# A gated cross-attention block with long convolutions and a feed-forward layer: stacks in three places, normalization one tile further ahead, weights fetched through ACT's queue

## The chip, the cores and the metric

The kernel runs on one core of a Trainium2 chip. Times are device microseconds of that core; lower is better. A core has TensorE (PE, matmuls; "PEld" is its weight load), VectorE (DVE), ScalarE (ACT), GpSimd (POOL) and SyncE (SP), which here only issues transfers. Each engine works through its own instructions in order and waits on semaphores. SP and ACT can both issue DMA transfers.

## The reference

The input x is 16 batches of 128 channels (16 groups h of 8 heads) of length 256. With `c` the context, both `k` and `bias` small inputs:

```
kv  = v[:, :, :, None, :] * c[:, :, None, :, :]      # v = layernorm(x); 8 x 8 products of heads in each group
y   = causal convolution of kv with k[h] (by FFT) + kv * bias
x   = x + tanh(g_xattn) * einsum('bhijl,bhil->bhjl', y, c)
g, u = x_n @ gate_w.T * gate_s, x_n @ up_w.T * up_s  # x_n = layernorm(x), 704 inner columns
x   = x + tanh(g_ffn) * ((silu(g) * u) @ down_w.T) * down_s
```

## The kernel before

A tile h (0 to 15) is one group h for all batches: 128 rows (batch and head) by 256 columns. The work is a pipeline over steps k = 0 to 19, in which each engine has its own hand-written order, and engines meet only at semaphores.

**Attention, tile k in step k.** The context c and the normalized v are split into a high and a low part (`c_high`, `v_high` on ACT, `c_low`, `v_low` on POOL), and SP copies these parts into "stacks" (`stack_c`, `stack_v`: four transfers of 128 KB each), so that a 32-row matmul gives the full product. PE's `scores(h, w)` then computes, in three waves w = 0, 1, 2, the products v with c into `g_ps`, which has one copy only. Each wave is emptied by two engines: `mask_most` on DVE (three quarters, times the Toeplitz matrix of k) and `take_quarter` on ACT (the last quarter, to `Gs`; POOL's `mask_quarter` multiplies it later). The next wave's matmuls wait for both. `mix(h, 0)` and `mix(h, 1)` on PE contract the masked waves with c; they run in step h + 1, between the waves of the next tile. `sum_skip` on PE and `skip_terms` on POOL make the bias term from `times_bias` on ACT (`vb`).

**Inputs.** `load(h)` on SP fetches a tile in two parts: `load_xc` (x and c, one transfer) and `load_rest` (c transposed, the Toeplitz matrix, and the bias as a transfer of 2 KB). `times_bias(h)` waits for both transfers of `load_rest(h)` (`rest_loaded`).

**Normalization.** `statistics1` on DVE, `inverse_std1` on POOL, then `center1` and `normalize1` on ACT, all for tile k + 2 in step k. The first tiles (`EARLY`) are normalized ahead of the steps by DVE (`early_normalize1`).

**Feed-forward, by pairs of tiles.** After `residual1`, `statistics2`, `inverse_std2` (POOL), `center2` and `normalize2`, PE transposes (`turn_x`), ACT and DVE split the result (`xT_high`, `xT_low`), and PE runs six units of gate and up projections (`unit`), whose results go through `silu` on ACT and `times_up` on DVE; `down` is the last projection. The first pair's units 0 to 3 are in step 3, units 4 and 5 in step 4.

**Weights.** `wgu` (1408 KB) and `wd` (704 KB) with its scale `wd_s` are fetched by SP between the first tiles. ACT copies `wgu` to `wgu_hi` at the end of step 1, DVE computes `wgu_lo` (`gate_up_low`) and scales `wd` at the end of step 2, all in one piece.

Of the kernel before, what the change touches and what calls it, by code (L numbers as in the profile page):

```python
# [9 lines left out]
INTER = 704  # L10
# [18 lines left out]
SLOTS = 5  # L29
# [3 lines left out]
EARLY = 2  # L33
# [25 lines left out]
def landed(h):  # L59

    return 16 * STACK * (h // 2 + 1)
# [26 lines left out]
def flamingo(nc, packed, scalars, gate_up_w, down_w, down_s, out):  # L88
# [7 lines left out]
    with ExitStack() as ctx:  # L96
# [52 lines left out]
        v_stacked, c_stacked = [sem(f"v_stacked{s}") for s in range(2)], [sem(f"c_stacked{s}") for s in range(2)]  # L149
# [58 lines left out]
        def _(sp):  # L208
# [18 lines left out]
            def stack_c(h):  # L227
                if not is_tile(h):
                    return
                if h >= 2:  # L230
                    sp.wait_ge(g_done, waves(h - 2, WAVES - 1))
                for part in range(2):
                    sp.wait_ge(c_lo_ready if part else c_hi_ready, h + 1)
                    for s in range(STACK):
                        if C_PART[s] == part:
                            sp.dma_start(c_stk[s::STACK, h % 2, :, :].bitcast(F32),  # L236
                                         c_sp[:, h % 2, part, :].bitcast(F32)).then_inc(c_stacked[h % 2], 16)

            def stack_v(h):
                if not is_tile(h):  # L240
                    return
                if h >= 2:
                    sp.wait_ge(g_done, waves(h - 2, WAVES - 1))
                for part in range(2):
                    sp.wait_ge(v_lo_ready if part else v_hi_ready, h + 1)
                    for s in range(STACK):
                        if V_PART[s] == part:
                            sp.dma_start(v_stk[s::STACK, h % 2, :, :].bitcast(F32),  # L248
                                         v_sp[:, h % 2, part, :].bitcast(F32)).then_inc(v_stacked[h % 2], 16)

            def store(pair):
                for s in range(2):
# [634 lines left out]
```

## Time and profile before

| | us |
|---|---|
| median of 3 runs (247.57 to 248.76) | 248.57 |
| the profiled execution, its own time | 247.24 |
| its span in the profile | 245.5 |
| PE busy in the span | 211.3 |
| DVE busy | 163.0 |
| ACT busy | 114.3 |
| POOL busy | 129.0 |

The span is what the profile shows; 1.7 us of the execution lie outside of it. PE's busy time contains waits inside the pipeline, so 86% is not a measure of peak. A line number such as L714 is that of the kernel before.

### The profile page before, as it was taken

The numbers are of one execution on the slowest core, as the hardware profiler recorded it, in microseconds if no ns is written. First come the engines' busy times: TensorE is split into PE (matmuls) and PEld (weight loads), VectorE is DVE, ScalarE is ACT, GpSimd is POOL, SyncE is SP. The second block draws the span as 40 slices with busy tenths as digits, with TensorE's granted clock in tenths as the row PEclk, the third lists the DMA queues.
The fourth block names the chain that finished last, engine by engine and source line by source line (L and its number), as shares of the span: only waits on it lengthen the run. The fifth ranks groups of instructions, "written<-read, shape, count | busy, mean of one in ns | idle before, by whom it ended". The sixth has DMA issues, their size and how long they took to land.

```text
span 245.5 us, 6147 instructions
## 1 busy us (share of the span) xinstructions
PE 211.3 (86%) x2352; PEld 165.3 (67%) x2352; DVE 163.0 (66%) x299; ACT 114.3 (47%) x242; POOL 129.0 (53%) x152
## 2 busy tenths in 40 slices
PE   7248536439999999999999999999998999999894
PEld 7124324128977687869686968697868786877883
DVE  5267655984696969696968696878776876733331
ACT  3234366244655366545555456446644633332220
POOL 6565846683475746675576467647753734200000
PEclk9955958955999999999999999999999999999999
DMA  5679982613316071626261626163332201000101
GB/s 146 197 235 323 344 267 68 227 34 120 118 42 238 18 235 54 198 64 215 89 220 40 214 88 210 51 205 97 113 105 89 87 3 44 2 3 1 43 3 43
DMA packets 28990, 30.01 MB, mean 122 GB/s; under 512 B 5344, under 2 KB 24864, under 8 KB 28832
## 3 DMA queue, kind: packets, MB, share of 16 engines
q1 hardware_dynamic: 28816, 29.60, 37.0%
q8 instruction: 19, 0.31, 0.5%
q14 instruction: 11, 0.09, 0.1%
q10 hardware_dynamic: 144, 0.01, 0.0%
HBM read 10.72 MB, written 2.10 MB: 52 GB/s over the span
## 4 chain that ended last, share of the span: by engine, by line
PE 63%; DVE 15%; SPq 6%; ACT 5%; issue 4%; DMA 4%; POOL 0%; DVEq 0%; ACTq 0%; POOLq 0%
PE unit_ps L798 18%; PE out_ps L736 13%; PE unit_ps L693 9%; PE g_ps L714 7%; PE unit_ps L694 7%; PE unit_ps L695 7%; DVE A L585 6%; DMA ins<-packed 4%; DVE h L623 2%; ACT gate L478 2%; SPq L236 2%; SPq L248 2%; PE turn_ps L748 2%; DVE wgu_lo L636 1%; DVE xT_lo L616 1%
## 5 line engine op out<-in xcount | busy, mean ns | idle before, releaser
L585 DVE TENSOR_TENSOR A<-g_ps,ins 128x1536 f32<-128x1536 f32 x48 | 84.2, 1754 | 32.7 <-PE g_ps L714 32.7
L347 POOL TENSOR_TENSOR A<-Gs,ins 128x512 f32<-128x512 f32 x48 | 61.4, 1280 | 43.9 <-ACT Gs L443 43.9
L693 PE MATMUL unit_ps<-xT_hi,wgu_hi 128*128 128x256 f32 x176 | 54.3, 308 | 3.1 <-DVE xT_lo L616 2.2
L736 PE MATMUL out_ps<-A,cT_wide 128*32 128x128 f32 (+1 forms) x1024 | 52.2, 347 | 0.0
L694 PE MATMUL unit_ps<-xT_lo,wgu_hi 128*128 128x256 f32 x176 | 50.4, 286 | 0.0
L695 PE MATMUL unit_ps<-xT_hi,wgu_lo 128*128 128x256 f32 x176 | 50.2, 285 | 0.0
L714 PE MATMUL g_ps<-c_stk,v_stk 32*128 32x128 f32 (+1 forms) x512 | 29.6, 330 | 23.2 <-DVE A L585 10.0
L714 PEld LDWEIGHTS g_ps<-c_stk,v_stk 32*128 32x128 f32 x512 | 20.3, 204 | 37.7 <-issue 19.8
L798 PE MATMUL unit_ps<-wd,h 128*128 128x256 f32 x192 | 44.6, 384 | 0.8 <-DVE h L623 0.8
L623 DVE SCALAR_TENSOR_TENSOR h<-unit_ps,scal,gate 128x256 f32<-128x256 f32 (+1 forms) x48 | 23.2, 484 | 26.6 <-ACT gate L478 26.4
L798 PEld LDWEIGHTS unit_ps<-wd,h 128*128 128x128 f32 x192 | 35.8, 190 | 6.5 <-DVE h L623 1.2
L736 PEld LDWEIGHTS out_ps<-A,cT_wide 128*32 128x32 f32 x1024 | 29.4, 115 | 15.7 <-issue 5.4
L443 ACT ACTIVATE Gs<-g_ps 128x512 f32<-128x512 f32 x48 | 28.9, 602 | 23.4 <-PE g_ps L714 23.3
L693 PEld LDWEIGHTS unit_ps<-xT_hi,wgu_hi 128*128 128x128 f32 x176 | 34.1, 194 | 7.3 <-DVE xT_lo L616 3.3
L478 ACT ACTIVATE gate<-unit_ps,scal 128x256 f32<-128x256 f32 (+1 forms) x48 | 22.3, 465 | 31.7 <-PE unit_ps L695 31.0
L694 PEld LDWEIGHTS unit_ps<-xT_lo,wgu_hi 128*128 128x128 f32 x176 | 34.2, 194 | 0.2
L695 PEld LDWEIGHTS unit_ps<-xT_hi,wgu_lo 128*128 128x128 f32 x176 | 34.1, 194 | 0.0
L300 POOL TENSOR_TENSOR rstd<-var_eps,minus_half 128x1 f32<-128x1 f32 x16 | 8.8, 548 | 21.5 <-DVE var_eps L556 21.5
L321 POOL TENSOR_TENSOR v_sp<-v,v_sp 128x256 fp32r<-128x256 f32 x16 | 12.1, 757 | 12.8 <-ACT v_sp L405 12.8
L307 POOL TENSOR_TENSOR rstd<-var_eps,minus_half 128x1 f32<-128x1 f32 x16 | 10.6, 660 | 15.4 <-DVE var_eps L570 15.4
L451 ACT ACTIVATE xn<-x,neg_mean 128x256 f32<-128x256 f32 x16 | 8.1, 507 | 14.9 <-DVE var_eps L570 14.9
L468 ACT ACTIVATE xT_hi<-turn_ps 128x256 fp32r<-128x256 f32 x16 | 6.1, 384 | 18.5 <-PE turn_ps L748 18.5
(49 smaller groups left out, 202.0 us busy)
## 6 DMA issues: line engine op xcount, KB each, us to landing
c_stk<-c_sp SPq DMA_DIRECT2D x64, 128.0 KB, 2.2
v_stk<-v_sp SPq DMA_DIRECT2D x64, 128.0 KB, 2.1
ins<-packed SPq DMA_DIRECT2D x31, 256.0 KB, 3.0
out<-res SPq DMA_DIRECT2D x16, 128.0 KB, 2.3
wgu<-gate_up SPq DMA_DIRECT2D x1, 1408.0 KB, 6.2
wd<-down SPq DMA_DIRECT2D x1, 640.0 KB, 6.8
ins<-packed SPq DMA_DIRECT2D x2, 128.0 KB, 2.6
ins<-packed SPq DMA_DIRECT2D x16, 2.0 KB, 2.9
```

The source lines that it names most:

```text
L321: nc.gpsimd.tensor_tensor(v_sp[:, h % 2, 1, :], v[:, h % 2, :], v_sp[:, h % 2, 0, :].bitcast(F32), ALU.subtract).then_inc(v_lo_ready, 1)
L347: nc.gpsimd.tensor_tensor(by_batch(A[:, a_slot(h, w), RG - 1, :], w), by_batch(Gs[:, w, :], w), T(h, w).unsqueeze(1).broadcast_to([P, n, B ...
L443: nc.scalar.activation(Gs[:, w, :], g_ps[:, RG - 1, :], ACT.Copy).then_inc(quarter_out, 1)
L478: nc.scalar.activation(gate[lo:P, u % 2, :], unit_ps[0:rows, u % 2, 0:TOK], ACT.Silu, scale=scal[0:rows, GS + u:GS + u + 1]).then_inc(silu ...
L585: nc.vector.tensor_tensor(by_batch(A[:, a_slot(h, w), 0:RG - 1, :].rearrange("p r n -> p (r n)"), w), by_batch(g_ps[:, 0:RG - 1, :].rearra ...
L623: nc.vector.scalar_tensor_tensor(out=h_all[lo:P, u, :], in0=unit_ps[lo:P, u % 2, at:at + TOK], scalar=scal[lo:P, US + u:US + u + 1], in1=g ...
L693: nc.tensor.matmul(dest, w_hi, a_hi, start=first, stop=False)
L694: nc.tensor.matmul(dest, w_hi, a_lo, start=False, stop=False)
L695: return nc.tensor.matmul(dest, w_lo, a_hi, start=False, stop=last)
L714: last = nc.tensor.matmul(g_ps[:, rg, n * width:(n + 1) * width], v_stk[rows, h % 2, bq, m], c_stk[rows, h % 2, bq, l], start=True, stop=True)
L736: last = nc.tensor.matmul(out_ps[rg * QUAD:(rg + 1) * QUAD, mb * P:L], w_at, A[:, a_slot(h, w), rg, n * width:(n + 1) * width], start=((mb ...
L798: last = nc.tensor.matmul(unit_ps[:, s, 0:L], h_all[:, u, sl], wd[:, u, :], start=(u == 0), stop=(u == NU - 1))
```

## The change

Four edits go together.

1. **Three places for stacks** (`DEEP = 3`): `v_sp`, `c_sp`, `v_stk`, `c_stk` and their semaphores have three places. SP, ACT and POOL prepare tile k + 3 in step k where they prepared k + 2. `v`, `vb` and `rstd` still have two places. Tile buffers go from five to six.
2. **Normalization one tile further ahead**: `EARLY = 3`, so that DVE normalizes tiles 0, 1 and 2 ahead of the steps, and steps normalize tile k + 3. `times_bias(1)` moves into step 0, and step 0 now has `times_bias(2)` and `times_bias(3)`.
3. **Weights by ACT's queue**: `wgu` is issued by ACT after `v_high(1)`, `wd` and `wd_s` at the end of step 0, and `wgu_hi` is made there as well.
4. **Portions**: the first part of `wgu_lo` comes at the end of step 1, the second at the end of step 2, the scaling of `wd` at the end of step 3. In step 3 `turn_x` and `xT_low` come earlier, and PE runs `unit(a, 0)` before the last wave.

SP's order and ACT's order, the diff cut to its core (every `h % 2` of the stacks becomes `h % DEEP`):

```diff
-SLOTS = 5
+SLOTS = 6
+DEEP = 3
-EARLY = 2
+EARLY = 3
...
             load_rest(0)
+            load_xc(2)
             stack_c(0)
             stack_v(0)
             load_rest(1)
-            load(2)
+            load_xc(3)
             stack_c(1)
             stack_v(1)
-            sp.dma_start(wgu[:, :, :], gate_up_w).then_inc(wgu_loaded, 16)
-            load(3)
-            sp.wait_ge(zero_ready, 1)
...
+            load_rest(2)
+            stack_c(2)
+            stack_v(2)
+            load_rest(3)
             load(4)
+            load(5)
...
-                stack_c(k + 2)
-                stack_v(k + 2)
-                load(k + 5)
+                stack_c(k + 3)
+                stack_v(k + 3)
+                load(k + 6)
...
             c_high(0)
+            spread_cT(0)
             v_high(0)
             c_high(1)
             times_bias(0)
             v_high(1)
-            times_bias(1)
-            spread_cT(0)
+            nc.scalar.dma_start(wgu[:, :, :], gate_up_w).then_inc(wgu_loaded, 16)
+            c_high(2)
+            v_high(2)
             for k in range(LAST + 1):
...
                 take_quarter(k, 0)
+                if k == 0:
+                    times_bias(1)
...
+                if k == 3:
+                    xT_high(k - 2)
                 take_quarter(k, 1)
...
                 normalize2(k - 1)
-                times_bias(k + 2)
-                if k == 1:
+                if k == 0:
+                    times_bias(2)
+                times_bias(k + 3)
+                if k == 0:
+                    act.wait_ge(zero_ready, 1)
+                    nc.scalar.dma_start(wd[:, 0:FULL, :], down_w[0:FULL * P, :].rearrange("(c p) n -> p c n", p=P)
+                                        ).then_inc(wd_loaded, 16)
+                    nc.scalar.dma_start(wd[P - REST:P, FULL, :], down_w[FULL * P:INTER, :]).then_inc(wd_loaded, 16)
+                    nc.scalar.dma_start(wd_s[:, :], down_s).then_inc(wd_loaded, 16)
                     act.wait_ge(wgu_loaded, 16)
                     for c in range(KC):
                         nc.scalar.activation(wgu_hi[:, c, :], wgu[:, c, :], ACT.Copy).then_inc(wgu_hi_ready, 1)
+                if k == 2:
                     act.wait_ge(wd_loaded, 3 * 16)
...
+                if k < 3:
+                    statistics1(k + 3)
+                if k == 3:
+                    xT_low(k - 2)
                 mask_most(k, 1)
...
-                if k == 2:
-                    gate_up_low(0)
-                    gate_up_low(1)
+                if k in (1, 2):
+                    gate_up_low(k - 1)
+                if k == 3:
...
-                if b is not None:
+                if b is not None or k == 3:
                     turn_x(k - 2)
                 scores(k, 1)
                 mix(k - 1, 1)
                 if b is not None:
                     unit(b, 4)
+                elif k == 3:
+                    unit(a, 0)
```

The first place is ACT's queue from the first wave of tile 0 to the first wave of tile 1. Before (L443 is `take_quarter`, L415 `times_bias`, L423 `c_high`, L388 to L405 the normalization, L434 the spread of c transposed; names in square brackets are semaphores):

```order
L415 ACTIVATE vb<-v,ins 128x256 [waits rest_loaded1,v_ready]
L434 ACTIVATE cT_wide<-ins 128x32x8 [waits wide_zeroed,rest_loaded0]
L443 ACTIVATE Gs<-g_ps 128x512 [waits g_done]
L423 ACTIVATE c_sp<-ins 128x256 [waits c_stacked0,xc_loaded2]
L443 ACTIVATE Gs<-g_ps 128x512 [waits g_done] x2
L388 ACTIVATE v<-ins,neg_mean 128x256 [waits v_lo_ready,moments1_ready]
L396 ACTIVATE v<-v,rstd 128x256 [waits rstd1_ready,centered1]
L405 ACTIVATE v_sp<-v 128x256 [waits v_stacked0,v_ready]
L415 ACTIVATE vb<-v,ins 128x256 [waits vbc_ready,rest_loaded2]
L443 ACTIVATE Gs<-g_ps 128x512 [waits quarter_masked,g_done]
```

After the change the same stretch of ACT's queue (L446 is `take_quarter`, L418 `times_bias`) reads:

```order
L446 ACTIVATE Gs<-g_ps 128x512 [waits g_done] x2
L391 ACTIVATE v<-ins,neg_mean 128x256 [waits v_lo_ready,moments1_ready]
L399 ACTIVATE v<-v,rstd 128x256 [waits rstd1_ready,centered1]
L408 ACTIVATE v_sp<-v 128x256 [waits v_stacked0,v_ready]
L418 ACTIVATE vb<-v,ins 128x256 [waits vbc_ready,rest_loaded2,v_ready]
L418 ACTIVATE vb<-v,ins 128x256 [waits vbc_ready,rest_loaded3]
L540 DMA wd<-down 128x5x256 [waits zero_ready]
L542 DMA wd<-down 64x256
L543 DMA wd_s<-down_s 128x256
L546 ACTIVATE wgu_hi<-wgu 128x1408 [waits wgu_loaded]
L546 ACTIVATE wgu_hi<-wgu 128x1408
```

Between the last waves of tile 0 (the first row) and the first of tile 1 (the row behind the last one) now stand a `times_bias` that waits for tile 3's second part, three DMA issues and the copy of `wgu`.

The second place is SP's queue after the change, from the stacks of tile 0 on (L237 and L249 are the stacks of c and v, L219 is `load_xc`, L223 and L225 are `load_rest`; a row with x4 is four transfers):

```order
L249 DMA v_stk<-v_sp 32x4x256 x4
L223 DMA ins<-packed 128x512
L225 DMA ins<-packed 128x1x4
L219 DMA ins<-packed 128x1x512
L237 DMA c_stk<-c_sp 32x4x256 x4
L249 DMA v_stk<-v_sp 32x4x256 x4
L223 DMA ins<-packed 128x512
L225 DMA ins<-packed 128x1x4
L237 DMA c_stk<-c_sp 32x4x256 x4
L249 DMA v_stk<-v_sp 32x4x256 x4
L223 DMA ins<-packed 128x512
L225 DMA ins<-packed 128x1x4
```

The last two rows are `load_rest(3)`. Before, tile 2's stacks came behind the weights and the loads of tiles 2 to 4:

```order
L248 DMA v_stk<-v_sp 32x4x256 x4
L267 DMA wgu<-gate_up 128x2816
L218 DMA ins<-packed 128x1x512
L222 DMA ins<-packed 128x512
L224 DMA ins<-packed 128x1x4
L270 DMA wd<-down 128x5x256
L272 DMA wd<-down 64x256
L273 DMA wd_s<-down_s 128x256
L218 DMA ins<-packed 128x1x512
L222 DMA ins<-packed 128x512
L224 DMA ins<-packed 128x1x4
L236 DMA c_stk<-c_sp 32x4x256 x4
```

The stacks of tile 2 have moved ahead of all loads of tile 4 and of the weights, and the second part of tile 3 has moved behind them.

## Rows read from the trace of the kernel before

**Rows 1.** Windows: busy us (instructions) of PE, PEld, DVE, ACT, POOL; PEclk, DMA share, GB/s

```profile
22.00:36.00 14.00, 7.28 (x106) 4.02 (x102) 7.74 (x14) 7.07 (x15) 9.72 (x12) 0.74 0.98 327
36.00:58.00 22.00, 12.71 (x187) 7.58 (x179) 16.66 (x21) 10.12 (x20) 14.84 (x13) 0.73 0.30 98
58.00:83.00 25.00, 24.94 (x272) 20.47 (x272) 17.94 (x34) 14.60 (x30) 13.94 (x17) 0.91 0.39 128
108.00:133.00 25.00, 24.55 (x302) 19.30 (x290) 19.24 (x37) 13.69 (x30) 15.40 (x19) 1.00 0.43 139
```

**Rows 2.** Timeline of PE, `scores`: start, duration, form, idle before it and releaser

```profile
23.98 0.80 PE L714 MATMUL g_ps<-c_stk,v_stk 32*128 32x256 f32 x8
...
34.38 0.80 PE L714 MATMUL g_ps<-c_stk,v_stk 32*128 32x256 f32 x8 [3.73 <-DMA v_stk<-v_sp]
38.90 0.50 PE L714 MATMUL g_ps<-c_stk,v_stk 32*128 32x256 f32 x8 [1.01 <-ACT Gs L443]
...
44.02 0.51 PE L714 MATMUL g_ps<-c_stk,v_stk 32*128 32x256 f32 x8 [0.52 <-DVE A L585]
...
66.24 0.51 PE L714 MATMUL g_ps<-c_stk,v_stk 32*128 32x256 f32 x8
68.62 0.50 PE L714 MATMUL g_ps<-c_stk,v_stk 32*128 32x256 f32 x8
```

**Rows 3.** Chain that ended last, 49 to 57 us: start, us, what

```profile
49.42 1.67 DVE wd L687
51.08 1.68 DVE A L585
...
52.81 0.80 PE g_ps L714 x8
53.61 2.72 PE out_ps L736 x40
```

**Rows 4.** Timeline of SP's queue: start, duration of issuing, what

```profile
4.58 2.54 SPq L236 DMA_DIRECT2D c_stk<-c_sp  x4
7.16 2.54 SPq L248 DMA_DIRECT2D v_stk<-v_sp  x4
...
18.02 0.59 SPq L267 DMA_DIRECT2D wgu<-gate_up  x1
```

**Rows 5.** DMA issues of L224 at 3.38, 10.37 and 20.21: KB, us to landing

```profile
ins<-packed SPq DMA_DIRECT2D x1, 2.0 KB, 3.1
ins<-packed SPq DMA_DIRECT2D x1, 2.0 KB, 2.6
ins<-packed SPq DMA_DIRECT2D x1, 2.0 KB, 7.1
```

**Rows 6.** Timeline of ACT

```profile
13.04 0.51 ACT L415 ACTIVATE vb<-v,ins 128x256 f32<-128x256 f32 x1 [4.17 <-DMA ins<-packed]
...
35.25 2.63 ACT L529 ACTIVATE wgu_hi<-wgu 128x1408 fp32r<-128x1408 f32 x2
...
50.73 0.57 ACT L443 ACTIVATE Gs<-g_ps 128x512 f32<-128x512 f32 x1
...
58.67 1.28 ACT L478 ACT_TABLE_LOAD   x1
```

**Rows 7.** Timeline of DVE and POOL, end of step 2

```profile
44.55 0.42 DVE L563 BATCH_NORM_STATS2 stats<-x 128x6 f32<-128x256 f32 x1
...
45.35 0.47 DVE L598 SCALAR_TENSOR_TENSOR skip<-turn_ps,tanh_g,ins 128x256 f32<-128x256 f32 x1
45.74 3.68 DVE L636 TENSOR_TENSOR wgu_lo<-wgu,wgu_hi 128x1024 fp32r<-128x1024 f32 x2
...
47.50 2.32 POOL L307 TENSOR_TENSOR rstd<-var_eps,minus_half 128x1 f32<-128x1 f32 x1
```

**Rows 8.** Groups by line: busy, mean ns of one, idle before it and releaser

```profile
L585 DVE TENSOR_TENSOR A<-g_ps,ins 128x1536 f32<-128x1536 f32 x48 | 84.2, 1754 | 32.7 <-PE g_ps L714 32.7
...
L623 DVE SCALAR_TENSOR_TENSOR h<-unit_ps,scal,gate 128x256 f32<-128x256 f32 (+1 forms) x48 | 23.2, 484 | 26.6 <-ACT gate L478 26.4
```

**Rows 9.** Chain that ended last, one matmul of a unit near the end

```profile
230.68 0.12 PE unit_ps L693
```

More of the change, by code:

```diff
@@ L148, in flamingo @@
         wgu_loaded, wd_loaded = sem("wgu_loaded"), sem("wd_loaded")
-        v_stacked, c_stacked = [sem(f"v_stacked{s}") for s in range(2)], [sem(f"c_stacked{s}") for s in range(2)]
+        v_stacked, c_stacked = [sem(f"v_stacked{s}") for s in range(DEEP)], [sem(f"c_stacked{s}") for s in range(DEEP)]
         const_step, ident_ready, members_ready, same_b_ready = (
@@ L229, in stack_c @@
                     return
-                if h >= 2:
-                    sp.wait_ge(g_done, waves(h - 2, WAVES - 1))
+                if h >= DEEP:
+                    sp.wait_ge(g_done, waves(h - DEEP, WAVES - 1))
                 for part in range(2):
@@ L241, in stack_v @@
                     return
-                if h >= 2:
-                    sp.wait_ge(g_done, waves(h - 2, WAVES - 1))
+                if h >= DEEP:
+                    sp.wait_ge(g_done, waves(h - DEEP, WAVES - 1))
                 for part in range(2):
@@ L356, in _ @@
             v_low(1)
+            inverse_std1(2)
+            c_low(2)
+            v_low(2)
             skip_terms(0)
@@ L402, in v_high @@
                 act.wait_ge(v_ready, h + 1)
-                if h >= 2:
-                    act.wait_ge(v_stacked[h % 2], landed(h - 2))
-                nc.scalar.activation(v_sp[:, h % 2, 0, :], v[:, h % 2, :], ACT.Copy).then_inc(v_hi_ready, 1)
+                if h >= DEEP:
+                    act.wait_ge(v_stacked[h % DEEP], landed(h - DEEP))
+                nc.scalar.activation(v_sp[:, h % DEEP, 0, :], v[:, h % 2, :], ACT.Copy).then_inc(v_hi_ready, 1)
             def times_bias(h):
@@ L420, in c_high @@
                 act.wait_ge(xc_loaded[h % SLOTS], xc_lap(h))
-                if h >= 2:
-                    act.wait_ge(c_stacked[h % 2], landed(h - 2))
-                nc.scalar.activation(c_sp[:, h % 2, 0, :], c_row(h), ACT.Copy).then_inc(c_hi_ready, 1)
+                if h >= DEEP:
+                    act.wait_ge(c_stacked[h % DEEP], landed(h - DEEP))
+                nc.scalar.activation(c_sp[:, h % DEEP, 0, :], c_row(h), ACT.Copy).then_inc(c_hi_ready, 1)
             def spread_cT(h):
@@ L498, in _ @@
                 else:
-                    c_high(k + 2)
+                    c_high(k + 3)
                 if k >= 1:
                     spread_cT(k)
+                if k == 3:
+                    xT_high(k - 2)
                 take_quarter(k, 1)
                 if b is not None:
-                    c_high(k + 2)
+                    c_high(k + 3)
                     silu(b, 4)
-                    center1(k + 2)
+                    center1(k + 3)
                     take_quarter(k, 2)
                     silu(b, 5)
-                    normalize1(k + 2)
-                    v_high(k + 2)
-                else:
-                    xT_high(k - 2)
+                    normalize1(k + 3)
+                    v_high(k + 3)
+                else:
+                    if k != 3:
+                        xT_high(k - 2)
                     take_quarter(k, 2)
@@ L671, in _ @@
                     statistics2(k - 1)
+                elif k <= 3:
+                    residual1(k - 1)
+                    mask_most(k, 2)
+                    if a is not None:
+                        times_up(a, 0)
+                        statistics1(k + 3)
+                        times_up(a, 1)
+                    statistics2(k - 1)
+                    if a is None:
+                        xT_low(k - 2)
                 else:
@@ L713, in scores @@
                         rows = slice(rg * QUAD, (rg + 1) * QUAD)
-                        last = nc.tensor.matmul(g_ps[:, rg, n * width:(n + 1) * width], v_stk[rows, h % 2, bq, m],
-                                                c_stk[rows, h % 2, bq, l], start=True, stop=True)
+                        last = nc.tensor.matmul(g_ps[:, rg, n * width:(n + 1) * width], v_stk[rows, h % DEEP, bq, m],
+                                                c_stk[rows, h % DEEP, bq, l], start=True, stop=True)
                 last.then_inc(g_done, 1)
@@ L832, in _ @@
                 elif a is not None:
-                    unit(a, 0)
+                    if k > 3:
+                        unit(a, 0)
                     unit(a, 1)
```

52 lines of the change are left out of this document (25 added, 27 removed).

## The prediction

> **What bounds the kernel now.** I read the windows first, then PE's timeline, then the chain, then the queues that feed them.
>
> From 58 us on PE is busy 24.94 of 25 us, and in a later pair of steps 24.55 of 25 us [rows 1]. PE work sets the pace there, and the change removes none of it. So what the change can move is the start-up. In 22 to 58 us PE is busy only 20 of 36 us; in 22 to 36 us the DMA engines are at a share of 0.98, and in 36 to 58 us at 0.30, so in the second half it isn't transfers that hold PE [rows 1].
>
> The start-up is one serial loop: a wave of scores, then DVE's mask of 1.75 us [rows 8] together with ACT's copy, then the next wave. What delays a wave delays everything. PE's timeline [rows 2] gives the milestones: second wave of tile 1 at 23.98, first wave of tile 2 at 34.38 (after 3.73 us of waiting for the stack of v), its second wave at 38.90 (1.01 us for ACT's copy), first wave of tile 3 at 44.02, first wave of tile 4 at 66.24, its second at 68.62. The chain [rows 3] and DVE's timeline [rows 7] show why tile 3's second wave is only at 52.81: DVE makes `wgu_lo` (3.68 us) and scales `wd` (1.67 us) before it masks.
>
> **Part 1: the reordered queues.** What is removed: tile 2's stacks no longer stand behind the weights, so the wait of 3.73 us goes, and ACT's wait of 1.01 us goes with `wgu_hi` having moved. But ACT has got a new wait at the end of step 0, `times_bias(3)`, for `load_rest(3)`. Behind it on ACT stand the three issues for `wd`, `wgu_hi`, and the copy of tile 1's first wave; behind that copy PE's second wave of tile 1, and with it DVE. This kind of wait has a precedent: `times_bias(1)` held ACT for 4.17 us until 13.04 [rows 6].
>
> When does `load_rest(3)` land? SP is a serial issuer: four stack transfers start at 4.58 and the next four at 7.16, so 0.645 us each [rows 4]. The first stack of v is issued at 7.16 now; ACT's spread of c transposed is ahead of `v_high(0)` and needs the bias of tile 0, issued at 3.38 and landed 3.1 us later [rows 5], so I put the first stack of v at 7.6. Counting from there: 4 + 2 + 1 + 4 + 4 + 2 + 4 + 4 + 2 = 27 issues; the 27th, the bias of tile 3, starts at 7.6 + 26 x 0.645 = 24.4. It lands 2.6 us later on idle engines and 7.1 us later behind the weights [rows 5]. I take 3.1, since by then `wgu`, issued near 10 us, has been moved: 27.5. The ends are 27.0 and 31.5.
>
> The ACT queue from there: the product with the bias 0.5 [rows 6] to 28.0; three DMA issues at about 0.6 each, as SP takes for one [rows 4], to 29.8; `wgu_hi` 2.65 to 32.4; the copy of the wave 0.6 [both rows 6] to 33.0. So the second wave of tile 1 starts at 33.0 against 23.98: **+9.0**. What came earlier on the way (tile 0's waves, new waits of DVE for tile 3's x) doesn't count, because this time hangs on SP's issues alone, and SP waits for no wave before tile 3's stacks.
>
> Here the Trainium skill speaks against the edit: "DMA: Bandwidth & Descriptors", section "Issuing engines are not separate DMA queues", says that transfers of all issuers run on the same 16 engines, so that another issuer only saves issue time. The trace shows that price as 0.645 us an issue: four issues moved to ACT are 2.6 us off SP, and about as much on ACT.
>
> **Part 2: from there, step by step.** I set the new order against the milestones.
>
> *Second wave of tile 1 to first of tile 2, 10.40 us before.* PE has been idle and is at half clock, so `mix(0, 1)` takes 2.72 as at 53.61 [rows 3] and the third wave starts 3.5 after the second; 1.2 until its result, 1.75 mask: 6.5. The stacks have long been there. **-3.9.**
>
> *Tile 2, 9.64 us before.* DVE first does the second statistics (0.8), the skip product (0.4) [rows 7] and now the first part of `wgu_lo`, 1024 of 2816 columns, 1.2. The mask ends at 4.1, ACT's copy about 0.4 later, because it is behind the second normalization: 4.5. Then statistics for tile 5, mask, wave, mask: 9.5. **-0.1.** The 1.01 us for ACT is gone, the portion has taken its place.
>
> *Tile 3 up to the first wave of tile 4, 22.22 us before.* DVE: statistics 0.8, `xT_low` 0.4, skip 0.4, the rest of `wgu_lo` 2.5, so 4.1 until it masks. POOL's inverse deviation took 2.32 us beside `wgu_lo` and ended when that did, 49.8 [rows 7]; the copy of the wave followed on ACT until 51.3 [rows 6], 1.9 us after DVE's end at 49.4 [rows 3, 7]. With `wd_s` (0.5) now also in between, the second wave starts at 4.1 + 1.9 + 0.5 = 6.5. `c_high`, the spread, `xT_high` and `xT_low` come next, 1.9 together, so the mask runs from 8.4 to 10.1. On PE `mix(2, 1)` at half clock is done at 10.0, unit 0 (12 matmuls at 0.12 [rows 9], twice that at half clock, 2.9) at 12.9, the third wave's result is there at 14.1. ACT copies it (0.6), loads the table for silu (1.28 [rows 6]), does silu, then DVE the product (about 0.5 each [rows 8]): 17.0. Units 2 and 3 at full clock are 1.5 each: 20.0. **-2.2.** So unit 0 fills PE's idle time, but units 2 and 3 now wait for silu of unit 0, which stands behind the last wave's copy.
>
> *First to second wave of tile 4, 2.38 us before.* DVE has, behind the 17.0: statistics 0.8, product 0.5, statistics 0.8, skip 0.4, the scaling of `wd` 1.7, product 0.5, then the mask 1.7: 23.4, so the second wave is 3.5 after the first. The scaling was paid before; it is in the way here again, since it moved one step on. **+1.1.**
>
> **Part 3: the later steps.** Stacks one tile further ahead, six tile buffers: at zero. PE's 24.55 busy of 25 us hide them. If there were a wait for stacks at that place, it would be worth at most the 0.45 us that PE isn't busy, per pair [rows 1].
>
> **The sum:** 9.0 - 3.9 - 0.1 - 2.2 + 1.1 = +3.9 us on the profiled execution's 247.24: 251.1. That execution is 1.3 us under the median of the runs shown; against the median the sum is 252.5. I take the middle, 251.8.
>
> A rule and the row on POOL: the row shows 2.32 us for an instruction of 0.55 us elsewhere beside `wgu_lo`. The Trainium skill's "SBUF — State Buffer", section "SBUF: two separate sides", says that VectorE with two SBUF inputs and GpSimd lock each other out for a whole instruction; by that rule and the row alike the second wave of tile 3 is at 6.5. Without such a lock it would be at 6.0 when the mask ends, and the sum 0.5 less.
>
> **Rivals.**
>
> *The start-up gives all of it back (no change).* The same wait on ACT, but the stages after it run as DVE alone would let them: clock up for both mixes (-1.3 each) and no hold of ACT at tile 3 (-0.5), with DMA issues on ACT at less than 0.6. The sum is then about +0.5: 248.5. For it: the clock in 36 to 58 us was 0.73, so full in part of it [rows 1]. Against: PE is idle for some 7 us ahead of 33.0.
>
> *The wait on ACT is hidden (faster).* If `load_rest(3)` landed by 19.2, the copy of tile 1's first wave would be on time (19.2 + 5.5 = 24.7), the 9.0 would be 0, and the rest gives -5.1: 242.8. That needs 27 issues in under 10 us, or 0.35 each, against 0.645 in the rows. From 19.2 on every us later is a us lost; the point at which it is even with before is a landing at 23.6.
>
> *The weights on their own queue crowd out SP's transfers (slower still).* `wgu` has 1408 KB in flight while SP's stacks of tile 1 and loads go out; if the backlog stays until 24 us, the landing takes 7.1 and not 3.1 us: +4.0, 255.8. For it: a share of 0.98 while weights and stacks overlapped [rows 1]. Against: `wgu` comes 14 us earlier than this load.
>
> **How the numbers follow.** Forecast (wait on ACT, most not given back) 0.62; crowding, 0.12; given back, 0.14; hidden, 0.12. The range leaves out the hidden case and the far end of crowding: 247.8 to 255.5. Faster by over 0.5% is 0.12, within 0.5% (about what a measurement of this kernel can tell from none) 0.14, slower 0.74.
>
> **What would show it.** Right: ACT's longest wait is `vb` for a load and ends near 27.5; PE idle for 6 us or more ahead of the second wave of tile 1, near 33; no wait for stacks at tile 2; first wave of tile 4 near 70; from there a pair of steps in 25 us as before. Wrong: `load_rest(3)` issued well before 24 us, or landed before 20; tile 4's first wave before 66; or a later pair in under 24.5 us.

## The result and the profile after

The changed kernel takes 250.84 us (median of 10 runs, 249.23 to 251.23), the kernel before 247.44 beside it on the same chip (10 runs, 246.55 to 248.76): a ratio of 1.0173, 95% interval 1.0140 to 1.0205. It is slower by 1.7%, where 251.8 us were forecast. The profiled execution took 251.09 us, its span is 249.2 us, 3.7 more than before.

PE's timeline of the changed kernel, its score waves only (start, duration, form, in brackets the idle time before and what ended it). `15.89` is tile 0's first wave, `33.98` is tile 1's second wave, `40.27` and `45.06` tile 2's first and second, `54.47` and `58.71` tile 3's, `69.78` and `73.17` tile 4's:

```profile
15.89 0.80 PE L748 MATMUL g_ps<-c_stk,v_stk 32*128 32x256 f32 x8 [7.93 <-DMA v_stk<-v_sp]
...
33.98 0.80 PE L748 MATMUL g_ps<-c_stk,v_stk 32*128 32x256 f32 x8 [5.79 <-ACT Gs L446]
37.43 0.77 PE L748 MATMUL g_ps<-c_stk,v_stk 32*128 32x128 f32 x16
40.27 0.51 PE L748 MATMUL g_ps<-c_stk,v_stk 32*128 32x256 f32 x8 [1.44 <-DVE A L603]
45.06 0.80 PE L748 MATMUL g_ps<-c_stk,v_stk 32*128 32x256 f32 x8 [1.90 <-ACT Gs L446]
49.13 1.12 PE L748 MATMUL g_ps<-c_stk,v_stk 32*128 32x128 f32 x16
54.47 0.80 PE L748 MATMUL g_ps<-c_stk,v_stk 32*128 32x256 f32 x8
58.71 0.51 PE L748 MATMUL g_ps<-c_stk,v_stk 32*128 32x256 f32 x8 [0.25 <-DVE A L603]
...
69.78 0.51 PE L748 MATMUL g_ps<-c_stk,v_stk 32*128 32x256 f32 x8
73.17 0.51 PE L748 MATMUL g_ps<-c_stk,v_stk 32*128 32x256 f32 x8 [1.08 <-DVE A L603]
```

Against [rows 2] the wait of 3.73 us for a stack at tile 2 is gone. In its place PE waits 5.79 us for ACT ahead of tile 1's second wave. The chain that ended last (start, us, what) says what ACT had been doing:

```profile
24.60 4.39 DMA ins<-packed
29.02 0.42 ACT vb L418
29.48 0.56 ACTq L542
30.08 0.59 ACTq L543
...
32.00 1.36 ACT wgu_hi L546
33.36 0.49 ACT Gs L446
...
33.98 0.80 PE g_ps L748 x7
```

The last transfer of tile 3's second part, the bias of 2 KB, is issued by SP at 24.60 and lands at 29.0. ACT stands in `times_bias(3)` for 2.48 us until then; the issues for `wd` and `wd_s`, the two parts of `wgu_hi`, and only then the copy `Gs` of a wave that PE finished long before come behind it. The windows (columns as in [rows 1]) show the same places as busy shares:

```profile
22.00:36.00 14.00, 7.29 (x71) 3.77 (x71) 5.90 (x8) 7.43 (x12) 5.98 (x9) 0.50 0.79 234
36.00:58.00 22.00, 15.57 (x181) 8.81 (x172) 15.97 (x25) 10.55 (x23) 15.61 (x17) 0.58 0.54 173
58.00:62.00 4.00, 3.75 (x62) 2.98 (x62) 3.17 (x4) 0.98 (x2) 3.48 (x4) 0.98 0.02 6
112.00:137.00 25.00, 24.55 (x301) 19.32 (x294) 19.22 (x37) 13.68 (x30) 15.41 (x18) 1.00 0.42 138
```

In 22 to 36 us DVE is busy 5.90 us against 7.74 before: it stands as well. PE's granted clock is 0.50 of full speed in 22 to 36 us and 0.58 in 36 to 58, where before it was 0.74 and 0.73 [rows 1]. The late pair of steps has the same 24.55 busy us in 25.

### The profile page after: what moved, and what is told of

Read it like the earlier page. It is cut to its first block, busy times and chain, and to the rows that moved or that the text cites. A ratio compares the mean times of both kernels' runs of the same rounds, so it can differ in the third digit from the quotient of the medians.

```text
span 249.2 us, 6140 instructions
## 1 busy us (share of the span) xinstructions
PE 213.5 (86%) x2352; PEld 165.6 (66%) x2352; DVE 163.3 (66%) x300; ACT 114.1 (46%) x240; POOL 129.0 (52%) x152
## 4 chain that ended last, share of the span: by engine, by line
PE 63%; DVE 13%; SPq 8%; ACT 6%; issue 5%; DMA 3%; POOL 1%; ACTq 1%; DVEq 0%; POOLq 0%
PE unit_ps L832 17%; PE out_ps L770 14%; PE unit_ps L727 8%; PE g_ps L748 8%; PE unit_ps L729 6%; PE unit_ps L728 6%; DVE A L603 6%; SPq L237 3%; DMA ins<-packed 3%; SPq L249 3%; DVE h L641 3%; ACT gate L481 2%; PE turn_ps L796 2%; PE turn_ps L782 1%; DVE xT_lo L634 1%
## 5 line engine op out<-in xcount | busy, mean ns | idle before, releaser
L727 PE MATMUL unit_ps<-xT_hi,wgu_hi 128*128 128x256 f32 x176 | 53.2, 302 | 4.2 <-DVE xT_lo L634 2.2
L770 PE MATMUL out_ps<-A,cT_wide 128*32 128x128 f32 (+1 forms) x1024 | 54.3, 358 | 0.0
L728 PE MATMUL unit_ps<-xT_lo,wgu_hi 128*128 128x256 f32 x176 | 49.4, 280 | 0.0
L729 PE MATMUL unit_ps<-xT_hi,wgu_lo 128*128 128x256 f32 x176 | 49.3, 280 | 0.0
L446 ACT ACTIVATE Gs<-g_ps 128x512 f32<-128x512 f32 x48 | 28.8, 599 | 33.4 <-PE g_ps L748 33.0
L770 PEld LDWEIGHTS out_ps<-A,cT_wide 128*32 128x32 f32 x1024 | 30.3, 118 | 16.3 <-issue 6.2
L727 PEld LDWEIGHTS unit_ps<-xT_hi,wgu_hi 128*128 128x128 f32 x176 | 33.1, 188 | 8.9 <-DVE xT_lo L634 3.3
L728 PEld LDWEIGHTS unit_ps<-xT_lo,wgu_hi 128*128 128x128 f32 x176 | 33.2, 189 | 0.1
L729 PEld LDWEIGHTS unit_ps<-xT_hi,wgu_lo 128*128 128x128 f32 x176 | 33.1, 188 | 0.0
L307 POOL TENSOR_TENSOR rstd<-var_eps,minus_half 128x1 f32<-128x1 f32 x16 | 8.8, 549 | 18.6 <-DVE var_eps L588 18.6
L300 POOL TENSOR_TENSOR rstd<-var_eps,minus_half 128x1 f32<-128x1 f32 x16 | 8.8, 549 | 16.6 <-DVE var_eps L574 16.6
L338 POOL TENSOR_TENSOR xs<-ins,skip 128x256 f32<-128x256 f32 x16 | 14.5, 912 | 0.0
```

Source lines behind the costliest of these rows:

```text
L338: nc.gpsimd.tensor_tensor(xs[:, h % 2, :], x_row(h), skip[:, h % 2, :], ALU.add).then_inc(xs_ready, 1)
L446: nc.scalar.activation(Gs[:, w, :], g_ps[:, RG - 1, :], ACT.Copy).then_inc(quarter_out, 1)
L727: nc.tensor.matmul(dest, w_hi, a_hi, start=first, stop=False)
L728: nc.tensor.matmul(dest, w_hi, a_lo, start=False, stop=False)
L729: return nc.tensor.matmul(dest, w_lo, a_hi, start=False, stop=last)
L770: last = nc.tensor.matmul(out_ps[rg * QUAD:(rg + 1) * QUAD, mb * P:L], w_at, A[:, a_slot(h, w), rg, n * width:(n + 1) * width], start=((mb ...
```

## The experiments

Twelve kernels ran: e1 to e8 and e12 are edits of the changed kernel, e9 to e11 of the kernel before. Ratios are to the kernel before in the same series. To compare with the changed kernel, take its 1.0173. It wasn't run again in the later series, and there the kernel before spread wider, from 243.7 to 249.3 us (one run of 403.37 aside). Two kernels with the same median, e3 and e12, have ratios of 1.0042 and 0.9996 in different series, so a difference of half a percent between series means nothing.

### Is it the wait for tile 3's load, and the work behind it?

**e1_rest3_early** issues that load ahead of tile 2's stacks.

```diff
             load_rest(2)
+            load_rest(3)
             stack_c(2)
             stack_v(2)
-            load_rest(3)
```

> The changed kernel, but SP issues the second part of tile 3 ahead of tile 2's stacks instead of behind them. Theory A (ACT's product with the bias of tile 3 waits for that transfer, and the copy of tile 1's first wave stands behind it, with three DMA issues and the copy of wgu, 4.2 us, in between): the transfer is issued some 5.2 us earlier, the product follows that of tile 2 at once at 26.5, and the second wave of tile 1 goes from 33.98 to about 31.5; the kernel is 2.0 to 2.5 us faster than the changed one, 248.3 to 248.8, still at or a little above the kernel before. Rival B (the weights of ACT's queue crowd out SP's transfers, and the late start of tile 0 is what costs): the second wave moves, but something later takes it back, and the time stays within 0.5 us of 250.8.

Measured: 248.22 us, ratio 1.0085 (1.0040 to 1.0131), span 246.4. PE's and ACT's timelines of this kernel:

```profile
30.90 0.80 PE L748 MATMUL g_ps<-c_stk,v_stk 32*128 32x256 f32 x8 [3.21 <-ACT Gs L446]
...
27.63 2.64 ACT L546 ACTIVATE wgu_hi<-wgu 128x1408 fp32r<-128x1408 f32 x2 [1.18 <-issue]
30.18 0.58 ACT L446 ACTIVATE Gs<-g_ps 128x512 f32<-128x512 f32 x1
```

ACT no longer waits for the load, and the wave is 3.1 us earlier. The 3.21 us that are left are the three issues and the copy of `wgu`. The time is what was expected.

**e2_copy_in_gap** leaves the load where it is and takes that work out of ACT's way: `wgu_hi` goes between two copies of step 1, the issues to the end of step 1.

```diff
+                    if k == 1:
+                        act.wait_ge(wgu_loaded, 16)
+                        for c in range(KC):
+                            nc.scalar.activation(wgu_hi[:, c, :], wgu[:, c, :], ACT.Copy).then_inc(wgu_hi_ready, 1)
                     if k != 3:
...
-                if k == 0:
+                if k == 1:
                     act.wait_ge(zero_ready, 1)
...
-                    act.wait_ge(wgu_loaded, 16)
-                    for c in range(KC):
-                        nc.scalar.activation(wgu_hi[:, c, :], wgu[:, c, :], ACT.Copy).then_inc(wgu_hi_ready, 1)
```

> The changed kernel, but ACT copies wgu to wgu_hi between the second and the third copy of tile 1's waves, and issues the transfers of wd and its scale at the end of step 1. The wait for tile 3's second part stays at the end of step 0. Theory A: the second wave of tile 1 starts about 3.9 us earlier, near 30.1, since only the wait and the product are left in front of it; the kernel takes about 247, as the kernel before. Rival B: the copy only moves behind the second wave and delays the third by as much: within 0.5 us of 250.8.

Measured: 247.16 us, ratio 1.0064 (1.0018 to 1.0109), span 244.3. PE and ACT:

```profile
29.34 0.80 PE L749 MATMUL g_ps<-c_stk,v_stk 32*128 32x256 f32 x8 [1.80 <-ACT Gs L446]
...
28.20 0.51 ACT L418 ACTIVATE vb<-v,ins 128x256 f32<-128x256 f32 x1 [2.30 <-DMA ins<-packed]
28.62 0.58 ACT L446 ACTIVATE Gs<-g_ps 128x512 f32<-128x512 f32 x1
```

The wait for the load stands alone here and costs PE 1.80 us; the wave is 4.6 us earlier, the span of the profiled execution 4.9 us shorter and the median 3.7 us lower. The expectation held.

**e3_both** does both.

> Both edits of the two kernels beside it: the second part of tile 3 is issued ahead of tile 2's stacks, and ACT's copy of wgu and the issues for wd are out of step 0. Theory A: ACT's queue no longer sets the second wave of tile 1; it starts when the first is masked, at 27.5 against 33.98, so 5 to 6.5 us faster than the changed kernel: 244.5 to 246, faster than before. Rival B (crowding is the cost): not under 247.

Measured: 246.55 us, ratio 1.0042 (0.9993 to 1.0092), span 245.5. Tile 1's second wave is at 27.70 with no wait, but the third then waits:

```profile
27.70 0.80 PE L749 MATMUL g_ps<-c_stk,v_stk 32*128 32x256 f32 x8
32.80 0.79 PE L749 MATMUL g_ps<-c_stk,v_stk 32*128 32x128 f32 x16 [2.21 <-DVE A L604]
```

In this kernel DVE has got to the statistics of tile 4 and waits for its x. What is gained at the second wave is mostly taken back by the next load, so the number falls short of the 244.5 to 246 expected. The times of e2 and e3 can't be told apart.

**e6_weights_on_sp** has SP issue the weights again, behind tile 1's stacks, in the changed order.

```diff
             stack_v(1)
+            sp.dma_start(wgu[:, :, :], gate_up_w).then_inc(wgu_loaded, 16)
+            sp.wait_ge(zero_ready, 1)
...
+            sp.dma_start(wd_s[:, :], down_s).then_inc(wd_loaded, 16)
             load_rest(2)
```

> The changed kernel, but SP issues wgu, wd and its scale, in the place that wgu had before the change (behind the stacks of tile 1); ACT issues none. If the move to ACT's queue is what costs, this should be faster than the changed kernel. Theory A says slower: four issues come ahead of tile 3's second part on SP (2.5 us) and its landing takes about 7 us behind the weights in place of 4.4, while ACT saves 1.7 us of issues: the second wave of tile 1 goes from 33.98 to about 37.5, and the kernel takes 253 to 255. Rival B (crowding by ACT's queue at the start is the cost): 247 to 250.

Measured: 253.33 us, ratio 1.0270 (1.0194 to 1.0346), span 251.5. SP issues tile 3's second part at 26.95 and ACT gets it at 32.6:

```profile
32.62 0.51 ACT L424 ACTIVATE vb<-v,ins 128x256 f32<-128x256 f32 x1 [4.66 <-DMA ins<-packed]
...
36.29 0.80 PE L748 MATMUL g_ps<-c_stk,v_stk 32*128 32x256 f32 x8 [11.03 <-ACT Gs L452]
```

This is as expected. So the part of the change that gives the weights another queue is worth some 2.5 us within this order (253.33 against 250.84; the intervals of the two ratios overlap by 0.1%). It is the order of the loads and of ACT's work that loses.

**e4_wgu_late** takes `wgu` away from tile 0's stacks: ACT issues it behind its last copy of step 0.

```diff
-            nc.scalar.dma_start(wgu[:, :, :], gate_up_w).then_inc(wgu_loaded, 16)
...
                     take_quarter(k, 2)
+                    if k == 0:
+                        nc.scalar.dma_start(wgu[:, :, :], gate_up_w).then_inc(wgu_loaded, 16)
```

> The changed kernel, but ACT issues the transfer of wgu behind the copy of tile 0's last wave (about 18 to 22 us) and not at 9.3 us. This takes away the crowding at the start: the first wave of tile 0 should start near 11.8 instead of 15.89. Theory A: this gives back nearly nothing, because the second wave of tile 1 hangs on SP's issues and on ACT's wait for tile 3's second part, and stays at 33 to 34.5: 249.8 to 251.3. Rival B: 4 us of the start come back: near 247.

Measured: 253.90 us, ratio 1.0311 (1.0223 to 1.0399), span 252.0. The expected 249.8 to 251.3 missed; the edit costs 3 us. Tile 0's first wave came at 11.62 instead of 15.89, but that isn't this edit's doing: in e1, e2, e3, e5, e7 and e12, in which `wgu` is issued as in the changed kernel, it came at 11.4 to 12.0. In these six ACT issued `wgu` some 0.3 us after SP issued tile 0's last stack transfer, in the changed kernel's profile 0.13 us before it. What the edit does give is at tile 1's first wave, 21.79 against 24.67 and, in e1, 24.17. In the timeline, ACT's issue of `wgu`, SP's issue of tile 3's second part, ACT's wait for it, and PE:

```profile
19.78 0.35 ACTq L524 DMA_DIRECT2D wgu<-gate_up  x1
24.80 0.70 SPq L225 DMA_DIRECT2D ins<-packed  x1
...
31.54 0.51 ACT L418 ACTIVATE vb<-v,ins 128x256 f32<-128x256 f32 x1 [7.87 <-DMA ins<-packed]
...
36.55 0.80 PE L749 MATMUL g_ps<-c_stk,v_stk 32*128 32x256 f32 x8 [11.25 <-ACT Gs L446]
```

And that transfer in the list of DMA issues, with KB and us to landing:

```profile
ins<-packed SPq DMA_DIRECT2D x1, 2.0 KB, 6.7
```

Moving tile 1's first wave 2.9 us forward gained nothing, since the load did not come with it; the load now followed `wgu` by 5 us, with the DMA engines at a share of 0.92 to 1.08 from 22 to 30 us, and took 6.7 us instead of 4.4.

Six kernels thus order by one number, the start of tile 1's second wave:

| | second wave of tile 1 | time |
|---|---|---|
| e3 | 27.70 | 246.55 |
| e2 | 29.34 | 247.16 |
| e1 | 30.90 | 248.22 |
| the changed kernel | 33.98 | 250.84 |
| e6 | 36.29 | 253.33 |
| e4 | 36.55 | 253.90 |

The changed kernel stands clear of e1, e2, e3 and e4 by the intervals; neighbours among e1, e2 and e3 don't stand clear of each other. e7 and e8 below, with an edit at tile 3, don't follow this order.

### Why does tile 3 start so late?

**e5_xT_first** puts DVE's `xT_low` of step 2 ahead of the last mask, so that PE needn't wait 3.09 us for it.

```diff
                 elif k <= 3:
                     residual1(k - 1)
+                    if a is None:
+                        xT_low(k - 2)
                     mask_most(k, 2)
...
                     statistics2(k - 1)
-                    if a is None:
-                        xT_low(k - 2)
```

> The changed kernel with one row of DVE's order put back in step 2: the low part of tile 0's transposed x comes before the mask of tile 2's last wave, not behind it and the second statistics. In the trace of the changed kernel PE's bias term of tile 3 waited 3.1 us for that row, and the skip product, the portion of wgu_lo and tile 3's first mask stood behind it. Theory C (this order is a cost of its own, on the path): DVE has 1.2 us of idle time in that place, so the row is free there; tile 3's first mask starts 1.8 us earlier, and the kernel is 1.3 to 2.0 us faster than the changed one, near 249.1. Rival: POOL and ACT, which hold the copy of tile 3's first wave, keep the second wave where it is, and the time stays within 0.5 us.

Measured: 251.84 us, ratio 1.0215 (1.0134 to 1.0296), span 249.7: no gain, where 249.1 was expected. Tile 3's first wave came 2.8 us earlier, at 51.63, and its second at 57.62 instead of 58.71; 0.7 us of this it had already at tile 1's second wave (33.27 against 33.98). DVE, POOL and ACT at that place:

```profile
52.48 2.02 DVE L654 TENSOR_TENSOR wgu_lo<-wgu,wgu_hi 128x1792 fp32r<-128x1792 f32 x1
...
53.20 1.89 POOL L321 TENSOR_TENSOR v_sp<-v,v_sp 128x256 fp32r<-128x256 f32 x1 [1.13 <-ACT v_sp L408]
55.05 0.55 POOL L307 TENSOR_TENSOR rstd<-var_eps,minus_half 128x1 f32<-128x1 f32 x1
...
55.69 0.51 ACT L462 ACTIVATE xn<-xn,rstd 128x256 f32<-128x256 f32 x1 [2.17 <-POOL rstd L307]
56.90 0.57 ACT L446 ACTIVATE Gs<-g_ps 128x512 f32<-128x512 f32 x1
```

With the wait gone, POOL's subtraction `v_sp` falls beside DVE's `wgu_lo` and takes 1.89 us (0.73 in the median), the inverse deviation comes behind it, and ACT's copy behind that. This is the hold that the prediction had put at this place: the second wave 5.99 us after the first. And PE's granted clock (window, columns as above) came back later:

```profile
56.00:62.00 6.00, 5.07 (x58) 3.58 (x59) 2.74 (x4) 3.06 (x8) 4.17 (x5) 0.59 0.15 48
```

In the changed kernel it is 0.82 in the same window. One microsecond at the second wave was left, and the clock took it: the 40 matmuls of the mix behind that wave took 2.74 us against 1.51, and tile 4's first wave is at 70.22 against 69.78.

### All repairs together

**e7_all_wgu_early** joins e2, e5, the product with tile 3's bias one step later, and the statistics of tiles 3 to 5 behind the last mask again.

```diff
                     times_bias(2)
-                times_bias(k + 3)
...
+                elif k == 1:
+                    times_bias(3)
+                    times_bias(4)
```

> The changed kernel with all waits found so far taken out except for wgu's time of issue: the product of tile 3 with the bias moves to the end of step 1, ACT's copy of wgu into the gap ahead of the third copy of tile 1's waves, the issues for wd to the end of step 1, DVE's first statistics for tiles 3 to 5 back behind the last mask of a step, and the low part of x as in the kernel beside this one. wgu is issued at 9.3 us as in the changed kernel. Sum by theory A: second wave of tile 1 at 26 to 28, then 6.5, 9, 13 us to the first waves of tiles 2 and 3 and the second of tile 3: 243 to 245. If crowding at the start matters now that nothing hides it, this is 1 to 4 us slower than the same kernel with wgu issued later.

**e8_all_wgu_mid** is the same with `wgu` issued as in e4.

> The kernel beside it, with wgu issued by ACT behind the copy of tile 0's last wave, about 19 us. In this kernel nothing of ACT waits for the second part of tile 3 until step 1, so the loss that the same move cost in the changed kernel should not come. First wave of tile 0 near 11.6, of tile 1 near 20.5, second of tile 1 near 24.5; the weights now meet tile 2's stacks, which land some 3 us later but are needed only at 30. Expected 241 to 243.5, 1 to 3 us under the kernel beside it and under the kernel before. Rival: the meeting with tile 2's stacks gives the old wait for stacks back, and it is no faster than the kernel beside it.

Measured: 249.21 us, ratio 1.0122 (1.0081 to 1.0163), and 251.21, ratio 1.0197 (1.0115 to 1.0278). Both missed by 4 us and more, and the later issue of `wgu`, expected to help, did not. Tile 1's second wave is at 26.10 and 24.51, earlier than in any other variant of the changed kernel, and then waits come back. The first is the next load: ACT of e7 stands 4.12 us, until 29.85, for tile 4's x. But e12 below, which is e7 without the two edits of DVE's order, meets that load too and is 2.7 us faster. The two are level at tile 2's first wave (34.40 and 34.42) and 4.1 us apart at tile 4's (68.98 and 64.84). PE and ACT of e7 in between, from the start of tile 3 on, and at the end PE's same mix in e12:

```profile
48.61 0.80 PE L753 MATMUL g_ps<-c_stk,v_stk 32*128 32x256 f32 x8 [0.90 <-DVE A L608]
55.47 0.80 PE L753 MATMUL g_ps<-c_stk,v_stk 32*128 32x256 f32 x8 [0.68 <-ACT Gs L446]
56.20 2.79 PE L775 MATMUL out_ps<-A,cT_wide 128*32 128x256 f32 x40
...
53.54 0.51 ACT L462 ACTIVATE xn<-xn,rstd 128x256 f32<-128x256 f32 x1 [2.23 <-POOL rstd L307]
...
54.16 1.54 PE L775 MATMUL out_ps<-A,cT_wide 128*32 128x256 f32 x40
```

This is what e5 showed: with `xT_low` early, POOL's `v_sp` falls beside `wgu_lo` (1.95 us, from 50.99 on), the inverse deviation and with it ACT come late, and tile 3's second wave comes 6.86 us after its first, against 4.25 in e12. Behind it the mix runs at the lower clock. So most of what e7 lacks against e12 is lost in tile 3, with the edit of e5; what the moved statistics add was not run alone.

**e12_gap_bias_later** keeps only e2 and the bias one step later.

> The changed kernel with ACT's copy of wgu in the gap of step 1 and the issues for wd at its end (the kernel that came to 247.2), and now also tile 3's product with the bias at the end of step 1, so that nothing in step 0 waits for tile 3's second part. Theory A in its plain form: the second wave of tile 1 from 29.34 to about 27, and 2 us faster, 245. Theory D: ACT meets the next load instead, c_high of tile 4, which waits for tile 4's x, issued only at 25.2 us because SP is a serial issuer; the third wave of tile 1 stays near 32 and the time within 0.5 us of 247.2.

Measured: 246.51 us, ratio 0.9996 (0.9955 to 1.0037), span 244.3. The 245 us of the plain theory missed; the other one, that ACT meets the next load, held. ACT and DVE wait for tile 4's x (they are free 2.5 to 2.8 us before it):

```profile
28.97 0.42 ACT L426 ACTIVATE c_sp<-ins 128x256 fp32r<-128x256 f32 x1 [2.76 <-DMA ins<-packed]
...
28.97 0.43 DVE L572 BATCH_NORM_STATS2 stats<-ins 128x6 f32<-128x256 f32 x1 [2.52 <-DMA ins<-packed]
```

This and e3 are the best of the changed kernel's variants, and they are no faster than the kernel before.

### The parts of the change on their own

**e9_before_stacks_first** is the kernel before with tile 2's stacks ahead of the weights and nothing else.

```diff
+            load(3)
+            stack_c(2)
+            stack_v(2)
             sp.dma_start(wgu[:, :, :], gate_up_w).then_inc(wgu_loaded, 16)
-            load(3)
```

> The kernel BEFORE with one edit in SP's order: tile 3's load and tile 2's stacks are issued ahead of wgu, wd and the rest, and not behind them. Everything else is the kernel before (two places, weights by SP). This does alone what the change did for tile 2's stacks, without a wait of ACT for tile 3's second part. Theory A: PE's wait of 3.73 us for the stacks and part of ACT's wait for tile 3's x go, and nothing takes their place but wgu, which lands near 31: first wave of tile 2 at about 29 and not 34.38, second at 35 and not 38.90; the kernel is 3 to 4.5 us faster than before, 242.5 to 244. Rival: as in the changed kernel the later waits (weights landing late, clock at half) take it all back: within 0.5% of before.

Measured: 247.59 us, ratio 1.0078 (1.0032 to 1.0123), span 246.4. PE and ACT:

```profile
29.99 0.80 PE L717 MATMUL g_ps<-c_stk,v_stk 32*128 32x256 f32 x8
37.63 0.80 PE L717 MATMUL g_ps<-c_stk,v_stk 32*128 32x256 f32 x8 [4.50 <-ACT Gs L446]
...
33.98 2.62 ACT L532 ACTIVATE wgu_hi<-wgu 128x1408 fp32r<-128x1408 f32 x2
```

Tile 2 starts 4.4 us earlier, with no wait for a stack, and its second wave is only 1.3 us earlier, since `wgu_hi` stands ahead of the copy. The rest went between that wave and tile 3's first, 7.26 us against 5.12, with PE's clock at 0.50 in 36 to 58 us. PE works without a pause from the second wave to the third in both kernels, so 1.7 us of it are the clock: 4.07 us against 2.37, most of it the mix (here, and in the kernel before):

```profile
38.36 2.79 PE L739 MATMUL out_ps<-A,cT_wide 128*32 128x256 f32 x40
...
39.34 1.51 PE L736 MATMUL out_ps<-A,cT_wide 128*32 128x256 f32 x40
```

The profiled execution is the slowest of this kernel's ten (248.25), so not all ten need show as much. The expected 242.5 to 244 missed; the rival, that later waits and the clock take the gain back, held, and the time is even a little outside its half percent.

**e10_before_portions** is the kernel before with step 3 in the changed order: the turning of x, its two halves, and unit 0 earlier, and the scaling of `wd` at the end of step 3.

```diff
-                if b is not None:
+                if b is not None or k == 3:
                     turn_x(k - 2)
                 scores(k, 1)
...
+                elif k == 3:
+                    unit(a, 0)
...
+                if k == 3:
                     dve.wait_ge(wd_s_ready, 1)
```

> The kernel BEFORE with the fourth edit alone, as far as it stands by itself: in step 3 the transposes of tile 1 and both halves of their split come ahead of the second wave, unit 0 of the first pair comes ahead of the third wave, and the scaling of wd moves from the end of step 2 to the end of step 3 (both parts of wgu_lo stay at the end of step 2). My sum had -2.2 us for step 3 and +1.1 us for the scaling in the way of tile 4, so 1.1 us faster than before, 245.5 to 247. Rival: the third wave, its copy and the table load behind unit 0 hold units 2 and 3, so that nothing is left: no difference.

Measured: 246.80 us, ratio 1.0018 (0.9973 to 1.0063). In its profile the stretch from tile 3's first wave to tile 4's first is 1.98 us shorter (44.08 to 64.32, before 22.22), and tile 4's second wave follows after 3.40 instead of 2.38. What is left of it, 1.0 us, can't be told from nothing in the times.

**e11_before_both** joins e9 and e10.

> The kernel BEFORE with both edits of the two kernels beside it. If they add up: 4 to 5 us faster than before, 241.5 to 243.5; if the second has no effect, as the first alone.

Measured: 247.64 us, ratio 1.0060 (1.0019 to 1.0102), like e9. The expected 241.5 to 243.5 missed.

## Why the prediction came out, and where it did not

**The wait on ACT** and the work behind it were forecast at the right engine, place and load, and the experiments e1, e2, e3, e4 and e6 show the two as the cause, in both directions. The issue was put at 24.4 and came at 24.60. The landing was mis-sized: 3.1 us taken, 4.4 measured, inside the bounds of 2.6 and 7.1. (The 2.6 us were not on idle engines, as the prediction has it: the DMA share of the kernel before is 0.64 in 10 to 12 us.) The second wave came at 33.98, +10.0 where the sum has +9.0. Two of the prediction's signs were not met as they stand: the wait for the load, 2.48 us, isn't ACT's longest, which is 4.40 us for tile 0's first wave, and PE was idle for 5.79 us and not for 6 or more. The queue behind the wait weighs more than the wait.

"DMA: Bandwidth & Descriptors" of the Trainium skill, section "Issuing engines are not separate DMA queues", had been held against the move of the weights. It says that another issuer saves only the time of issuing. The runs agree: issuing from ACT saves some 2.5 us (e6), and with `wgu` on ACT's queue 5 us ahead of it, SP's 2 KB transfer still takes 6.7 us (e4).

**To tile 2's first wave** 6.3 us, forecast 6.5: -4.1 instead of -3.9.

**Tile 2** is the step that failed. The forecast has it at 9.5 us, -0.1; it took 14.2, +4.6. Two things were left out of it. PE needs the bank of `turn_ps` free for tile 3's skip sum, and that hangs on DVE's `xT_low(0)`, which the change puts behind the mask and the second statistics of step 2, an edit that the cut diff of the change doesn't show. This wait is 3.09 us; tile 3's first wave came 2.4 us after the last mask ended. And between the second and the third wave PE does the mix and the turning at half clock, 4.07 us, so that the last mask started at 50.31, 10.0 us into the tile, and not at 7.75: 2.3 us. PE and DVE of the changed kernel there:

```profile
53.34 1.19 PE L796 MATMUL turn_ps<-vbc,same_b 128*128 128x256 f32 x2 [3.09 <-DVE xT_lo L634]
...
50.31 1.76 DVE L603 TENSOR_TENSOR A<-g_ps,ins 128x1536 f32<-128x1536 f32 x1 [1.17 <-PE g_ps L748]
52.78 0.41 DVE L634 TENSOR_TENSOR xT_lo<-turn_ps,xT_hi 128x256 fp32r<-128x256 f32 x1
54.97 2.02 DVE L654 TENSOR_TENSOR wgu_lo<-wgu,wgu_hi 128x1792 fp32r<-128x1792 f32 x1
```

**Tile 3** was forecast at 20.0 us, -2.2; it took 15.3, -6.9. The statistics and `xT_low`, put here at 1.2 us, had been paid in tile 2; the granted clock was 0.98 in 58 to 62 us, so that the third wave came 3.49 us after the second, where 6.4 had been reckoned at half clock; and POOL's inverse deviation slipped in before `wgu_lo`:

```profile
54.56 0.55 POOL L307 TENSOR_TENSOR rstd<-var_eps,minus_half 128x1 f32<-128x1 f32 x1
55.14 2.44 POOL L338 TENSOR_TENSOR xs<-ins,skip 128x256 f32<-128x256 f32 x1
```

It is another instruction that is stretched beside `wgu_lo`: `xs`, 2.44 us against 0.72 for the same one at 43.41. On that one ACT's copy doesn't wait. So the rule of "SBUF — State Buffer" of the Trainium skill, section "SBUF: two separate sides", by which VectorE with two SBUF inputs and GpSimd lock each other out for a whole instruction, agrees with the trace (`xs` ends 0.6 us after `wgu_lo`), but the 6.5 us forecast for the second wave were 4.24: here a few tenths of a microsecond in the order decide which of POOL's instructions is held. e5 shows the other case, 5.99. Tiles 2 and 3 together took 29.5 us, and 29.5 had been forecast: two misses of 4.7 us cancelled, and that much of the closeness of the sum is luck.

**Tile 4's second wave** came 3.39 us after its first, forecast 3.5; e10 measures the same by itself, 3.40.

**The later steps** were put at zero. From tile 4's second wave to the end of the span it is 176.0 us against 176.9 before, so that +4.55 at that wave became +3.7 of span, beside a sum of +3.9. The changed kernel is still 4.5 us behind at tile 12's first wave (166.20 and 170.72) and 3.8 at tile 14's (191.54 and 195.32); what gives it back there was not traced.

**Of the rivals**, crowding is seen in tile 0, though not where it was looked for. SP's last stack transfer of tile 0, which follows ACT's issue of `wgu` at 9.33 by 0.13 us, took 6.3 us to land, and the first wave came at 15.89. Tile 3's x, issued 2 us later, took 6.4 us. In e1, e2, e3, e5 and e12 the stack transfer went out ahead of `wgu` and was not slowed, but tile 3's x took about 7 us to land, and DVE waited 2.1 to 2.4 us for it in step 0; in e4, with `wgu` later, it took 3.0 us and DVE didn't wait. In the changed kernel ACT's wait, which ended at 29.0, hid all of this.

The rival in which the wait is hidden was priced at 242.8, and e3 and e12, in which it is, take 246.5: the price was too low by nearly 4 us. It had the 9.0 at 0, but in e12 tile 1's second wave is still at 27.17, 3.2 us after that of the kernel before, of which DVE's wait for tile 3's x is 2.2; and its third waits for the next load. e9 shows another removed wait, that of 3.73 us for the stack, whose gain later ones took back.

**Left open:** how much of the gain that e3, e9 and e11 lack is the clock alone, and how much the waits. No run changed one without the other; stretches in which PE works without a pause give 1.7 us to the clock in e9 and 1.2 us in e5. The kernel before itself varies with it: in the series of e9 it took 243.7 to 244.9 us in the eight runs with a mean granted clock of 0.944, and 245.5 to 249.1 in the others, at 0.937 or less. No run of e3, e9 or e11 was above 0.938.

## What to carry to other kernels

When loads are reordered, follow each new wait to everything that is queued behind it on the same engine: here a wait for 2 KB with a weight copy and three issues behind it delayed the next copy of a wave and held PE for 5.79 us; the wait alone held it for 1.80 (e2), the work alone for 3.21 (e1). In this start-up, where one queue issues nearly all the transfers, a removed wait led to the next transfer that hadn't landed (e3, e7, e12), so price the next one before the gain is counted. A repair can also move work beside something that stretches it (e5, e7). A sum that comes out right isn't proof of its terms; compare stage by stage.

## What the runs showed of the hardware

A small transfer has no short time of its own. The same 2 KB landed in 4.4 us here and in 6.7 us with 1,408 KB issued 5 us before it from another queue, where 2.6 us had been seen at a DMA share of 0.64 [rows 5]. A stack transfer of 128 KB that SP issued 0.13 us behind these 1,408 KB took 6.3 us to land; issued 0.3 us ahead of them it took 2.2 (e1). PE's granted clock stayed near half level for long stretches with gaps between its waves, 0.50 in 22 to 36 us and 0.58 in 36 to 58, and 40 matmuls of the mix took 2.7 to 2.8 us there against 1.5 at full clock. What makes it rise was not tested.
